# ScalarE's function tables loaded by hand in a five-block fp32 network, and the experts' relus one slot later

## The chip, the cores and the metric

One core of a Trainium2 chip runs the whole program in one launch. The metric is the time of one execution on the device in microseconds (us), given as the median of several runs. The engines are TensorE (PE; its weight loads are shown as PEld), VectorE (DVE), ScalarE (ACT), GpSimd (POOL) and SyncE (SP, which here issues the DMAs). ScalarE evaluates functions such as exp, ln, silu and gelu from a set of tables. An instruction ACT_TABLE_LOAD puts one set in place, and it stands in ScalarE's own stream of instructions. Functions such as relu, copy, abs and identity work with whatever set is in place.

## The reference

The input is x of shape (16, 128, 16, 16) in fp32, 16 images of 256 tokens with 128 channels. Seven layers follow each other, each added to its own input:

```
x = x + L0_conv(_ln_c(x))          # causal dilated convolution along the channels' time axis
t = t + L0_ffn(_ln_t(t))           # mixture of 8 experts, the best 2 by softmax; per expert relu(t w1 + b1) w2 + b2
x = x + L1_conv(...)               # Mamba: projection, silu, softplus, selective scan, gate, projection
x = x + L1_ffn(...)                # Haar wavelet, gelu on the low band
x = x + L2_conv(...)               # kernels made per image, two grouped convolutions
t = t + L2_ffn(...)                # fp8-rounded matmul
x = x + L3_conv(...)               # 8 experts, best 2: relu(t w1), relu(. w2), . w3
x = x + L3_ffn(...)                # Haar wavelet, gelu
```

The Mamba's softplus and its scan are the places where ScalarE's exp and ln are used most:

```
delta = jax.nn.softplus(dt @ W_dt.T + b_dt)
h = jnp.exp(d_t[:, :, None] * A) * h + (d_t * u_t)[:, :, None] * B_t[:, None, :]
y = jnp.einsum('nds,ns->nd', h, C_t)
```

## The kernel before

The tokens are cut into 8 chunks of 512 (two images each). Five blocks run one after the other: the first convolution, the *head* (layer 0's experts fused with layer 1's Mamba, `layer01`), layer 1's Haar network, layer 2's convolution, and the *tail* (layer 2's fp8 matmul, layer 3's experts and layer 3's Haar network, `layer23`).

The head runs in steps. Step c works at three chunks at once: the scans of chunk c, the projections, silu and softplus of chunk c+1, and the experts of chunk c+2. A step has 32 slots, u = 0 to 31, and in each slot every engine has a short list of what it does. The order on each engine is the order in which the code of `step` is written; engines meet by semaphores alone, and no engine overtakes within its own list. The middle steps 1 to 4 stand in a hardware loop of two steps each time round; steps -3 to 0 and 5 up to the last are written out.

In slot u ScalarE computes `decays(c, u + 1)` (L857): exp of delta times A, 128x510, which is a factor of the scan of unit u+1. VectorE makes the inflow (L714) and the scan itself (L721), 32 of them in a chunk; GpSimd multiplies each state with C (L589); TensorE sums these (L980). Two buffers hold the decays (`dec_bank`), so that ScalarE may run about one unit ahead of the scan. SyncE loads the lanes of delta from DRAM (L552), 256 loads of 512 KB in the run.

Between the decays ScalarE has these: silu (L827) in slot 16; softplus in two halves, `soft_parts` (relu and abs, L834, L835), `soft_exp` (exp and 1+x, L840, L842) and `soft_log` (Ln, L845), one half in slots 0 to 2 and the other in slots 18 to 20; copies out of PSUM (L850, L810, L819, L822, L866); the router's exp (L287) in slot 23; and `hide` (L875), the relu of one tile of an expert's hidden layer. `hide` is called in each even slot. TensorE's `up` (L1043) fills the one bank `h_bank` that hide(t) empties, so up(t+1) waits for hide(t); `down` (L1051) takes a pair of hidden tiles, and VectorE's `add_experts` (L739) adds what comes out to the residual stream.

The tail has steps of 8 expert slots e. In each slot ScalarE has `relu1` (L1850) of one expert and `relu2` (L1854); TensorE's first matmul of an expert (L1938) fills a bank that relu1 empties, so that of the next expert waits for this relu1; the second matmul (L1943) stands to relu2 in the same way, and the third (L1950) reads what relu2 wrote. In slot 6 ScalarE does the router's exp for the next chunk (L287), right ahead of the next relu1, and in slots 3 and 4 the gelu of the Haar network (L1863).

In the kernel before no table load is written in the code: a load stands ahead of an activation wherever the function that it needs is not in the set that is in place. As the order on ScalarE shows, exp and ln are taken there from two sets, so that each Ln is ringed by two loads.

Of the kernel before, what the change touches and what calls it, by code (L numbers as in the profile page):

```python
# [34 lines left out]
class Core:  # L35
# [56 lines left out]
    def clear_last_layer(self):  # L92

        if self.index > 0:
            self.nc.gpsimd.sem_clear(self.ranges[(self.index - 1) % 2])


class Norm:
# [334 lines left out]
def layer01(core):  # L433
# [12 lines left out]
    with ExitStack() as ctx:  # L446
# [77 lines left out]
        with nc.Block() as block:  # L524
# [273 lines left out]

            @block.scalar
            def _(act):  # L800
                def set_a():
                    act.wait_ge(a_loaded, 16 * S)
                    nc.scalar.activation(a_exp[:], a_log[:], ACT.Exp).then_inc(a_done, 1)
                    act.wait_ge(zero_set, 1)
# [17 lines left out]
                        nc.scalar.activation(uz[:, k, n, :], work.bank[:], ACT.Copy).then_inc(work.freed, 1)  # L822

                def silu(c, k):
                    for name in ("in2", "in3"):
                        have(act, name, c)
                    nc.scalar.activation(uz[:, k, :, :], uz[:, k, :, :], ACT.Silu).then_inc(silu_done, 1)  # L827

                def soft_parts(c, p):
                    f = 2 * c + p  # L830
# [46 lines left out]
                def step(c, k):  # L877
                    for u in range(UNITS):
                        if has(c) and u + 1 < UNITS:
                            decays(c, u + 1)  # L880
                        elif has(c, 1) and u + 1 == UNITS:
                            if before_first(c):
                                act.wait_ge(lanes_set, 8)
                                act.wait_ge(bank_zero, 2)
                            decays(c + 1, 0)
                        if u == 0 and has(c):
                            soft_parts(c, 1)
                        if u == 1 and has(c):
                            soft_exp(c, 1)
                        if u == 2 and has(c):  # L890
                            soft_log(c, 1)
                        if u in (3, 9, 20) and has(c):
                            copy_c(c, {3: 1, 9: 2, 20: 3}[u])
                        if u == 10 and has(c, 1):
                            columns(c + 1, 1 - k)
                        if u in (12, 13, 14, 15) and has(c, 1):
                            copy_uz(c + 1, 1 - k, u - 12)
                        if u == 11 and has(c, -1):
                            columns_y(c - 1)
                        if u == 19 and has(c, 3):  # L900
                            columns_f(c + 3, 1 - k)
                        if u == 16 and has(c, 1):
                            silu(c + 1, 1 - k)
                        if u == 18 and has(c, 1):
                            soft_parts(c + 1, 0)
                        if u == 19 and has(c, 1):
                            soft_exp(c + 1, 0)
                        if u == 20 and has(c, 1):
                            soft_log(c + 1, 0)
                        if u == 23 and has(c, 3):  # L910
                            router.exponentials(act, c + 3)
                        if u == 26 and has(c, 1):
                            copy_c(c + 1, 0)
                        if u == 29 and has(c, 3):
                            weight_rows(c + 3)
                        if u % 2 == 0 and u < 30 and has(c, 2):
                            hide(c + 2, u // 2 + 1)
                        if u == 30 and has(c, 3):
                            hide(c + 3, 0)

                loop_of_steps(act, step, {FIRST_STEP + 1: set_a})
# [190 lines left out]
def haar_ffn(core, layer, out=False):  # L1112
# [9 lines left out]
    with ExitStack() as ctx:  # L1122
# [15 lines left out]
        with nc.Block() as block:  # L1138
# [62 lines left out]
            @block.scalar  # L1201
            def _(act):
                core.wait_weights(act, layer)
                act.wait_ge(setup, 2)

                def columns(c, k):
                    act.wait_ge(sums_ready, c + 1)
                    nc.scalar.activation(pair_sum[:, k, :], sums[:, 0:TP], ACT.Copy).then_inc(sums_copied, 1)

                def gelu(c, k):  # L1210
                    for n in range(HC):
                        if n % 2 == 0:
                            act.wait_ge(h_ready, 2 * c + n // 2 + 1)
                        nc.scalar.activation(hidden[:, k, n, :], h_bank[k][n // 2][:, n % 2 * TP:(n % 2 + 1) * TP],
                                             ACT.Gelu, bias=fc1_b[:, n:n + 1]).then_inc(hidden_ready, 1)

                def first():
                    columns(0, 0)
                    gelu(0, 0)

                def step(c, k, more):
                    act.wait_ge(change_ready, c + 1)
                    nc.scalar.activation(change[:, k, :].rearrange("p (t two) -> p t two", two=2),
                                         down0[:, 0:TP].unsqueeze(2).to_broadcast([P, TP, 2]),
                                         ACT.Identity, bias=half_b2[:, 0:1], scale=0.5).then_inc(change_copied, 1)
                    if more:
                        columns(c + 1, 1 - k)
                        gelu(c + 1, 1 - k)

                steps(act, first, step)  # L1230
# [362 lines left out]
def layer23(core):  # L1593
# [12 lines left out]
    with ExitStack() as ctx:  # L1606
# [57 lines left out]
        with nc.Block() as block:  # L1664
# [171 lines left out]
            @block.scalar  # L1836
            def _(act):
                core.wait_weights(act, "l3f")

                def columns_q(c, k):  # L1840
                    act.wait_ge(q_turned, c + 1)
# [30 lines left out]
                def step(c, k):  # L1872
                    for e in range(E):
                        if e + 2 < E and has(c):
                            relu1(c, e + 2)
                        if e + 2 >= E and has(c, 1):
                            relu1(c + 1, e + 2 - E)
                        if e + 1 < E and has(c):
                            relu2(c, e + 1)
                        if e + 1 == E and has(c, 1):  # L1880
                            relu2(c + 1, 0)
                        if e == 2 and has(c, -1):
                            if isinstance(c, int) and c == 1:
                                act.wait_ge(w_up_set, 2)
                            columns_f(c - 1, 1 - k)
                        if e in (3, 4) and has(c, -1):
                            gelu(c - 1, 1 - k, e - 3)
                        if e == 4 and has(c, 1):
                            columns_x(c + 1, 1 - k)
                        if e == 6 and has(c, -1):  # L1890
                            copy_change(c - 1, 1 - k)
                        if e == 6 and has(c, 1):
                            router.exponentials(act, c + 1)
                        if e == 7 and has(c, 2):
                            columns_q(c + 2, k)

# [291 lines left out]
```

## Time and profile before

| | |
|---|---|
| median of 3 runs | 1314.57 us (1314.57 to 1316.65) |
| profiled execution | 1308.42 us |
| its span, first to last instruction | 1306.6 us |
| mean granted TensorE clock | 0.842 of full speed |
| busy: PE, DVE, ACT, POOL | 1019.2, 1010.9, 626.0, 520.5 us |
| the head's middle chunks | some 95 to 100 us each (403 to 502 us is chunk 2's) |
| the tail's middle chunks | some 28.6 us each |

The page of the profile has the busy time of each engine, and the groups of instructions by line, with their busy time, the mean time of one, and the idle time that the engine had ahead of them. "idle ... <- X" names what came last before an instruction started. The timeline's rows give the start in us, the length in us, the engine, the line and operation, and in square brackets the idle time ahead of the instruction with its releaser; rows with x2 or more put neighbours of the same kind together. A wait on an engine that is not the bound of its stage costs nothing.

### The profile page before, as it was taken

Reading aid. Unit: us, or ns where it says so; the run is one execution under the profiler, and the core shown is the slowest. Engines: PE = TensorE matmul, PEld = TensorE weight load, DVE = VectorE, ACT = ScalarE, POOL = GpSimd, SP = SyncE. Lnnn points to the kernel's source line nnn. Section 1 sums busy time; section 2 is a strip of 40 time slices with the busy share of each in tenths; the row PEclk is TensorE's granted clock in tenths of the full one; section 3 lists DMA queues with packets and bytes.
Section 4 is the critical chain, followed back from the end, with each engine's and each line's share of the span. In section 5 each row is a group of like instructions: output and inputs, shape, how many; then the busy total and the mean of one; then the engine's idle time right before and its main releaser. Section 6 shows DMA issues by size and latency. Waiting matters only on the chain. (4 is left out here: it accounts for less than half of the span.)

```text
span 1306.6 us, 16809 instructions
## 1 busy us (share of the span) xinstructions
PE 1019.2 (78%) x4346; PEld 588.4 (45%) x4346; DVE 1010.9 (77%) x2454; ACT 626.0 (48%) x991; POOL 520.5 (40%) x433
## 2 busy tenths in 40 slices
PE   5599877887787888878786473536967869999996
PEld 4355533443443443434442211114855536666665
DVE  5543589989989889998988977864567779788863
ACT  0034657555555555565575464322414325555553
POOL 1101265655645545655656656541141022222200
PEclk9789988888889787887989675656956969999998
DMA  5000587986977786977879779952000000000000
GB/s 191 4 2 1 132 208 174 210 196 166 212 184 177 176 195 167 214 179 194 206 173 228 197 181 240 240 131 89 0 1 0 1 1 1 9 9 8 16 9 17
DMA packets 50759, 154.80 MB, mean 118 GB/s; under 512 B 10370, under 2 KB 12260, under 8 KB 50428
## 3 DMA queue, kind: packets, MB, share of 16 engines
q1 hardware_dynamic: 45904, 149.84, 47.7%
q10 hardware_dynamic: 4780, 4.13, 1.0%
q8 instruction: 27, 0.44, 0.2%
q14 instruction: 48, 0.39, 0.1%
HBM read 143.46 MB, written 10.49 MB: 118 GB/s over the span
## 5 line engine op out<-in xcount | busy, mean ns | idle before, releaser
L589 POOL TENSOR_TENSOR l1c_read<-l1c_state,l1c_c 128x512 f32<-128x512 f32 x256 | 328.0, 1283 | 312.7 <-DVE l1c_state L721 304.9
L721 DVE TENSOR_TENSOR_SCAN l1c_state<-l_dec_bank,l1c_inflow 128x512 f32<-128x512 f32 x256 | 310.5, 1213 | 32.1 <-ACT l_dec_bank L857 31.9
L857 ACT ACTIVATE l_dec_bank<-l1c_lanes,l1c_a_neg 128x510 f32<-128x510 f32 x256 | 173.7, 685 | 143.3 <-DMA l1c_lanes<-scratch 73.5
L1051 PE MATMUL l_fy_bank<-w_l0f_w,l0f_hidden 128*128 128x128 f32 x1024 | 160.4, 305 | 60.1 <-DVE xt L739 60.0
L1051 PEld LDWEIGHTS l_fy_bank<-w_l0f_w,l0f_hidden 128*128 128x128 f32 x1024 | 141.3, 211 | 145.1 <-issue 87.5
L714 DVE TENSOR_TENSOR l1c_inflow<-l1c_lanes,l_b_bank 128x512 f32<-128x512 f32 x256 | 172.2, 673 | 28.3 <-DMA l1c_lanes<-scratch 20.3
L1043 PE MATMUL l_h_bank<-l0f_xc,w_l0f_w 128*128 128x512 f32 x256 | 157.6, 701 | 8.0 <-ACT l0f_hidden L875 8.0
L875 ACT ACTIVATE l0f_hidden<-l_h_bank,w_l0f_b 128x512 f32<-128x512 f32 x128 | 87.4, 682 | 118.1 <-PE l_h_bank L1043 117.5
L739 DVE SCALAR_TENSOR_TENSOR xt<-l_fy_bank,l0f_combine,xt 128x128 f32<-128x128 f32 (+1 forms) x256 | 75.7, 336 | 54.0 <-PE l_fy_bank L1051 53.8
L980 PE MATMUL l_y_bank<-l1c_read,l1c_fold 128*32 128x512 f32 x512 | 88.3, 770 | 31.7 <-POOL l1c_read L589 31.7
L1777 DVE SCALAR_TENSOR_TENSOR xt<-l_y_bank,l3c_combine,xt 128x128 f32<-128x128 f32 (+1 forms) x256 | 72.0, 344 | 41.4 <-PE l_y_bank L1950 40.0
L1950 PEld LDWEIGHTS l_y_bank<-w_l3c_w,l3c_hidden 128*128 128x128 f32 x512 | 66.1, 191 | 32.4 <-issue 17.7
L1938 PE MATMUL l_h_bank<-l3c_xc,w_l3c_w 128*128 128x512 f32 x128 | 68.9, 621 | 1.3 <-ACT l3c_hidden L1850 1.3
L1043 PEld LDWEIGHTS l_h_bank<-l0f_xc,w_l0f_w 128*128 128x128 f32 x256 | 45.8, 217 | 51.8 <-issue 37.2
L1950 PE MATMUL l_y_bank<-w_l3c_w,l3c_hidden 128*128 128x128 f32 x512 | 68.7, 277 | 0.0
L1854 ACT ACTIVATE l3c_hidden<-l_h_bank 128x512 f32<-128x512 f32 x64 | 38.2, 597 | 61.8 <-PE l_h_bank L1943 61.8
L1943 PE MATMUL l_h_bank<-l3c_hidden,w_l3c_w 128*128 128x512 f32 x128 | 66.4, 601 | 0.0
L1850 ACT ACTIVATE l3c_hidden<-l_h_bank 128x512 f32<-128x512 f32 x64 | 38.1, 595 | 33.2 <-PE l_h_bank L1938 33.2
L980 PEld LDWEIGHTS l_y_bank<-l1c_read,l1c_fold 128*32 128x32 f32 x512 | 11.2, 121 | 94.8 <-POOL l1c_read L589 56.3
L126 POOL TENSOR_TENSOR l3f_rstd<-l3f_vareps,minus_half 128x4 f32<-128x4 f32 x8 | 8.1, 1014 | 91.4 <-DVE l3f_vareps L120 91.4
L966 PE MATMUL l_b_bank<-l1c_uz,l1c_w_lanes 64*128 64x512 f32 x64 | 43.8, 770 | 0.4 <-DVE l1c_inflow L714 0.4
L970 PE MATMUL l_work_bank<-l1c_uz,l1c_w_lanes 64*128 64x512 f32 x64 | 43.3, 761 | 0.2 <-ACT l0f_xc L866 0.2
(264 smaller groups left out, 1702.2 us busy)
## 6 DMA issues: line engine op xcount, KB each, us to landing
l1c_lanes<-scratch SPq DMA_DIRECT2D x256, 512.0 KB, 6.3
scratch<-l1c_delta SPq DMA_DIRECT2D x16, 512.0 KB, 3.1
xt<-in_x SPq DMA_DIRECT2D x8, 256.0 KB, 5.9
w_l0f_w<-in_l0f_w ACTq DMA_DIRECT2D x2, 1024.0 KB
out<-xt SPq DMA_DIRECT2D x8, 256.0 KB, 2.0
w_l3c_w<-in_l3c_w SPq DMA_DIRECT2D x3, 512.0 KB, 4.4
w_l1f_fc<-in_l1f_fc ACTq DMA_DIRECT2D x2, 256.0 KB, 2.7
w_l2c_fuse<-in_l2c_fuse SPq DMA_DIRECT2D x2, 256.0 KB, 2.9
```

Of the source, the lines that this page charges most:

```text
L589: nc.gpsimd.tensor_tensor(read[:, u % READS, :], state[:, u % STATES, :], c_all[:, group(u) % 2, :], ALU.mult).then_inc(read_done, 1)
L714: nc.vector.tensor_tensor(inflow[:, u % DEEP, :], lanes[:, u % RING, 1, :], b_bank[group(u) % 2][:], ALU.mult).then_inc(inflow_ready, 1)
L721: nc.vector.tensor_tensor_scan(state[:, u % STATES, :], dec_bank[u % 2][:], inflow[:, u % DEEP, :], 0.0, ALU.mult, ALU.add).then_inc(state ...
L739: nc.vector.scalar_tensor_tensor(tile, fy_bank[:, i * P:(i + 1) * P], router.combine[:, k, i, e:e + 1], tile, ALU.mult, ALU.add).then_inc( ...
L857: nc.scalar.activation(images(dec_bank[u % 2][:]), images(lanes[:, u % RING, 0, :]), ACT.Exp, scale=a_neg[:, j:j + 1]).then_inc(decay_read ...
L875: nc.scalar.activation(hidden[:, t % 4, :], h_bank[:], ACT.Relu, bias=w["l0f_b1"][:, e, f:f + 1]).then_inc(hidden_ready, 1)
L980: mm = nc.tensor.matmul(y_bank[QUART * i:QUART * i + QUART, :], fold[:, quad, :, :], read[:, (BURST * b + i) % READS, :], start=False, sto ...
L1043: nc.tensor.matmul(h_bank[:], w["l0f_w1"][:, e, f * P:(f + 1) * P], fxc[:, k, :], start=True, stop=True).then_inc(h_ready, 1)
L1051: mm = nc.tensor.matmul(fy_bank[:, i * P:(i + 1) * P], hidden[:, (FT * e + f) % 4, i * P:(i + 1) * P], w["l0f_w2"][:, e, f, :], start=(f = ...
L1777: nc.vector.scalar_tensor_tensor(tile, y_bank[e % 2][:, i * P:(i + 1) * P], router.combine[:, k, i, e:e + 1], tile, ALU.mult, ALU.add).the ...
L1938: nc.tensor.matmul(h1[:], w["l3c_w1"][:, e, :], xc[:, k, :], start=True, stop=True).then_inc(h1_ready, 1)
L1950: mm = nc.tensor.matmul(y_bank[e % 2][:, i * P:(i + 1) * P], hidden2[:, e % 2, i * P:(i + 1) * P], w["l3c_w3"][:, e, :], start=True, stop= ...
```

## The change

A helper `load_set` writes a table load by hand into ScalarE's stream. Three sets are named by number: one for gelu, one that has both exp and ln, one for silu. Since one load by hand drops all loads that were put in by themselves, every block gets its own:

- Head: the set for exp and ln is loaded once at the start; `silu` loads the silu set ahead of itself and the exp and ln set right behind itself. No load stands around Ln any more.
- Head: `hide` moves from the even slots to the odd ones, from slot u = 2j to u = 2j + 1, behind the decays of that slot; the first tile of the next chunk moves from slot 30 to 31.
- Layer 1's Haar network and the tail: the gelu set is loaded at the block's start. In the tail the exp and ln set is loaded ahead of the router's exp and the gelu set right behind it, in slot 6; before, the second of these two loads stood in slot 3 of the next step ahead of the gelu that needs it.

```diff
+GELU_SET, EXP_LN_SET, SILU_SET = 10, 6, 18
+
+def load_set(nc, number):
+
+    nc.scalar.add_instruction(mybir.InstLoadActFuncSet(name=nc.get_next_instruction_name(), act_func_set_id=number))
...
             @block.scalar
             def _(act):
+                load_set(nc, EXP_LN_SET)
+
                 def set_a():
...
                 def silu(c, k):
+                    load_set(nc, SILU_SET)
                     for name in ("in2", "in3"):
                         have(act, name, c)
                     nc.scalar.activation(uz[:, k, :, :], uz[:, k, :, :], ACT.Silu).then_inc(silu_done, 1)
+                    load_set(nc, EXP_LN_SET)
...
-                        if u % 2 == 0 and u < 30 and has(c, 2):
+                        if u % 2 == 1 and u < 31 and has(c, 2):
                             hide(c + 2, u // 2 + 1)
-                        if u == 30 and has(c, 3):
+                        if u == 31 and has(c, 3):
                             hide(c + 3, 0)
...
                 core.wait_weights(act, layer)
+                load_set(nc, GELU_SET)
                 act.wait_ge(setup, 2)
...
                 core.wait_weights(act, "l3f")
+                load_set(nc, GELU_SET)
...
                         if e == 6 and has(c, 1):
+                            load_set(nc, EXP_LN_SET)
                             router.exponentials(act, c + 1)
+                            load_set(nc, GELU_SET)
```

The order on ScalarE in the head's loop, slots 19 to 22 of a step, in the kernel before (the names: l1c_log is the Ln, l_dec_bank the decays, l0f_hidden a hide, l1c_c a copy):

```order
L840 ACTIVATE l1c_soft<-l1c_soft 128x512
L842 ACTIVATE l1c_one<-l1c_soft,ones 128x512
L140 REGISTER_ALU
L857 ACTIVATE l_dec_bank<-l1c_lanes,l1c_a_neg 128x2x255
L850 ACTIVATE l1c_c<-l_work_bank 128x512
L845 ACT_TABLE_LOAD
L845 ACTIVATE l1c_log<-l1c_soft,ones 128x512
L874 REGISTER_ALU
L875 ACTIVATE l0f_hidden<-l_h_bank,w_l0f_b 128x512
L140 REGISTER_ALU
L857 ACT_TABLE_LOAD
L857 ACTIVATE l_dec_bank<-l1c_lanes,l1c_a_neg 128x2x255
```

The same place on ScalarE in the changed kernel (its lines are 8 to 14 higher; L869 is decays, L887 hide, L857 the Ln):

```order
L852 ACTIVATE l1c_soft<-l1c_soft 128x512
L854 ACTIVATE l1c_one<-l1c_soft,ones 128x512
L886 REGISTER_ALU
L887 ACTIVATE l0f_hidden<-l_h_bank,w_l0f_b 128x512
L148 REGISTER_ALU
L869 ACTIVATE l_dec_bank<-l1c_lanes,l1c_a_neg 128x2x255
L862 ACTIVATE l1c_c<-l_work_bank 128x512
L857 ACTIVATE l1c_log<-l1c_soft,ones 128x512
L148 REGISTER_ALU
L869 ACTIVATE l_dec_bank<-l1c_lanes,l1c_a_neg 128x2x255
L886 REGISTER_ALU
L887 ACTIVATE l0f_hidden<-l_h_bank,w_l0f_b 128x512
```

Both loads around the Ln are gone, and the hide that stood between the Ln and the next decays now stands behind these decays; the hide of the slot before it has come down to the row behind l1c_one.

The order on ScalarE in the tail, slots 5 and 6 of a step, in the kernel before (l3f_change is a copy out of PSUM, l3c_expd the router's exp, l3c_hidden relu1 and relu2 in turn):

```order
L1854 ACTIVATE l3c_hidden<-l_h_bank 128x512
L1868 ACTIVATE l3f_change<-l_b_bank,l3f_half_b 128x512
L287 ACT_TABLE_LOAD
L287 ACTIVATE l3c_expd<-l3c_shifted 128x32
L1850 ACTIVATE l3c_hidden<-l_h_bank 128x512
L1854 ACTIVATE l3c_hidden<-l_h_bank 128x512
```

And in the changed kernel, where L103 is the line of load_set, L295 the router's exp, L1864 relu1 and L1868 relu2:

```order
L1868 ACTIVATE l3c_hidden<-l_h_bank 128x512
L1882 ACTIVATE l3f_change<-l_b_bank,l3f_half_b 128x512
L103 ACT_TABLE_LOAD
L295 ACTIVATE l3c_expd<-l3c_shifted 128x32
L103 ACT_TABLE_LOAD
L1864 ACTIVATE l3c_hidden<-l_h_bank 128x512
L1868 ACTIVATE l3c_hidden<-l_h_bank 128x512
```

A second load now stands between the router's exp and the next relu1; the load that stood ahead of the gelu in slot 3 is no longer there.

## Rows read from the trace of the kernel before

**Rows 1.** The page, its span and its busy times by engine.

```profile
span 1306.6 us, 16809 instructions
PE 1019.2 (78%) x4346; PEld 588.4 (45%) x4346; DVE 1010.9 (77%) x2454; ACT 626.0 (48%) x991; POOL 520.5 (40%) x433
```

**Rows 2.** Stretches: window, us, busy PE PEld DVE ACT POOL, clock, DMA share, GB/s.

```profile
403.00:502.00 99.00, 76.84 (x318) 37.48 (x316) 86.74 (x155) 55.12 (x81) 53.24 (x43) 0.88 0.76 181
1149.00:1178.00 29.00, 28.86 (x150) 19.73 (x148) 23.90 (x94) 16.20 (x29) 6.68 (x6) 1.00 0.03 10
```

**Rows 3.** The list of waits: engine, line, releaser: us in total, times, longest.

```profile
ACT l0f_hidden L875 <- PE l_h_bank L1043: 117.5, 70, 5.5
PE l_fy_bank L1051 <- DVE xt L739: 60.0, 30, 4.5
DVE l1c_state L721 <- ACT l_dec_bank L857: 31.9, 26, 2.8
...
PE l_h_bank L1043 <- ACT l0f_hidden L875: 8.0, 10, 2.5
```

**Rows 4.** Groups by line on ScalarE: the table loads with their mean ns.

```profile
L857 ACT ACT_TABLE_LOAD x22 | 28.2, 1283 | 0.4
...
L845 ACT ACT_TABLE_LOAD x16 | 20.5, 1283 | 0.3
...
L1863 ACT ACT_TABLE_LOAD x7 | 9.0, 1283 | 0.1
```

**Rows 5.** Timeline of ScalarE around the second Ln of chunk 2.

```profile
499.43 1.28 ACT L845 ACT_TABLE_LOAD   x1
500.73 0.72 ACT L845 ACTIVATE l1c_log<-l1c_soft,ones 128x512 f32<-128x512 f32 x1
501.36 0.67 ACT L875 ACTIVATE l0f_hidden<-l_h_bank,w_l0f_b 128x512 f32<-128x512 f32 x1
502.04 1.28 ACT L857 ACT_TABLE_LOAD   x1
503.34 1.30 ACT L857 ACTIVATE l_dec_bank<-l1c_lanes,l1c_a_neg 128x510 f32<-128x510 f32 x2
```

**Rows 6.** Timeline of VectorE: scans that waited for decays, in five places.

```profile
309.94 1.22 DVE L721 TENSOR_TENSOR_SCAN l1c_state<-l_dec_bank,l1c_inflow 128x512 f32<-128x512 f32 x1 [1.76 <-ACT l_dec_bank L857]
...
473.36 1.22 DVE L721 TENSOR_TENSOR_SCAN l1c_state<-l_dec_bank,l1c_inflow 128x512 f32<-128x512 f32 x1 [0.92 <-ACT l_dec_bank L857]
...
596.97 1.22 DVE L721 TENSOR_TENSOR_SCAN l1c_state<-l_dec_bank,l1c_inflow 128x512 f32<-128x512 f32 x1 [1.76 <-ACT l_dec_bank L857]
...
679.47 1.22 DVE L721 TENSOR_TENSOR_SCAN l1c_state<-l_dec_bank,l1c_inflow 128x512 f32<-128x512 f32 x1 [2.41 <-ACT l_dec_bank L857]
...
777.20 1.22 DVE L721 TENSOR_TENSOR_SCAN l1c_state<-l_dec_bank,l1c_inflow 128x512 f32<-128x512 f32 x1 [2.23 <-ACT l_dec_bank L857]
```

**Rows 7.** Timeline of TensorE: a transpose of chunk 3's input.

```profile
468.44 0.47 PE L938 MATMUL l_work_bank<-w_const_ident,l1c_xn 128*128 128x128 f32 x1 [5.99 <-POOL l1c_xn L582]
```

**Rows 8.** Timeline of ScalarE in the tail, chunk 2's slots 6 and 3.

```profile
1147.91 0.23 ACT L287 ACTIVATE l3c_expd<-l3c_shifted 128x32 f32<-128x32 f32 x1
1148.05 0.58 ACT L1850 ACTIVATE l3c_hidden<-l_h_bank 128x512 f32<-128x512 f32 x1
...
1162.05 1.28 ACT L1863 ACT_TABLE_LOAD   x1
```

**Rows 9.** The chain of waits in the tail: start, us, what.

```profile
1149.15 0.91 PE l_h_bank L1938 x2
```

**Rows 10.** Timeline of TensorE in the tail, behind chunk 0's router exp.

```profile
1091.78 1.12 PE L1938 MATMUL l_h_bank<-l3c_xc,w_l3c_w 128*128 128x512 f32 x2 [0.66 <-ACT l3c_hidden L1850]
```

**Rows 11.** Timeline of TensorE in the head: a matmul group after a long wait.

```profile
409.50 2.08 PE L1051 MATMUL l_fy_bank<-w_l0f_w,l0f_hidden 128*128 128x128 f32 x8 [3.93 <-DVE xt L739]
...
413.98 1.16 PE L1051 MATMUL l_fy_bank<-w_l0f_w,l0f_hidden 128*128 128x128 f32 x8
```

## The prediction

> **What bounds the kernel now.** I read the page first, then the busy times by stretch, the list of waits, the groups by line on ScalarE, and last the timelines at the places that the change touches. The page says that TensorE is busy 78% and VectorE 77% of the span of 1306.6 us, ScalarE only 48% [rows 1]. Such averages hide that the two stages with many table loads have different limits. In the head, a step of 99 us has VectorE busy for 86.74 and TensorE for 76.84 us; in the tail, TensorE is busy for 28.86 of 29 us [rows 2]. So in the head a table load counts only where VectorE waits behind it, and in the tail wherever it makes TensorE wait at all, since there is no slack there to win a delay back.
>
> The list of waits says how often this happens in the head: VectorE's scans waited 26 times for decays, 31.9 us in all [rows 3]. That is the most that a quicker ScalarE could give there, and it has to be sorted by what ScalarE was doing each time.
>
> **The head's loads.** A load takes 1283 ns. The 16 loads ahead of Ln go, and with them 16 of the 22 ahead of the next decays; the other loads ahead of decays belong to silu, mostly, and stay as the load behind it [rows 4]. In the timeline of the second Ln of a chunk ScalarE runs load, Ln, hide, load, decays without a gap, from 499.43 to 503.34 [rows 5]. The scan of that unit started at about 504.06, after 1.76 us of idleness. Chunks 1 to 4 show the same wait of 1.76 us at the same slot; the first and the last of the four are shown [rows 6]. Without the loads ScalarE is 2 x 1.28 = 2.56 us earlier there, and the hide that stood between Ln and decays is now behind the decays, while another hide (0.67) comes in ahead. So decays come about 2.5 us earlier, more than the scan had waited: all of 1.76 goes, four times, 7.04 us. What is late next is VectorE itself, which goes from inflow to scan without a stop.
>
> Chunk 6 has no experts and no hide there; its scan at 777.20 waited 2.23 us [rows 6], behind two loads of 2.56 us. All of it goes: 2.23 us. After this place the last chunk waits for its lanes; what they wait for (the scale of delta on GpSimd behind the scans) comes as much earlier, so I count the gain as kept. Its bounds are 0 and 2.23.
>
> In chunk 5 the scan at 679.47 waited 2.41 us [rows 6], but behind silu with its two loads, which the change keeps: 0, between -0.3 and +0.3. In slots 12 and 14 of each chunk the scan waits 0.92 us or so (473.36 is one of them, [rows 6]) behind copies of the projection, where no load stands. Moving hide away lets the decays go some 0.6 us earlier, but VectorE's next adds and ScalarE's copies hang on a chain that starts at TensorE's transpose, which waited 5.99 us for GpSimd [rows 7]. I take 0; the bounds are 0 and 2 x 0.6 in 6 chunks, 7.2 us of gain. The written-out steps ahead of the first scan lose four loads, and get each hide later: 0, between -0.5 and +0.5. The load at the head's start lies in front of any work.
>
> **The hides a slot later.** A slot is about 99/32 = 3.1 us. ScalarE stood idle 117.5 us in 70 hides because it had come to them before TensorE had filled the bank, that is 1.7 us each; TensorE waited for a hide only 10 times, 8.0 us [rows 3]. So a hide that is called 3.1 us later is done some 1.4 us later than now, not 3.1, and TensorE's next matmul may be as much late. Of this TensorE has cover: it waited 60.0 us for VectorE's adds alone [rows 3], and the head leaves it 22 us of each 99 idle [rows 2]. And the decays behind a hide no longer wait for TensorE. I take 0. If the cover fails, VectorE's add waits for TensorE; that is the third rival.
>
> The head's sum: -7.04 - 2.23 = -9.3 us, between 0 and -17.
>
> **Layer 1's Haar network and the tail's start.** The gelu load at a block's start lies where ScalarE waits for its first data: 0, between -1.3 and 0.
>
> **The tail's loads.** Here the change takes a load out at one place and puts one in at another. The load that goes is that ahead of gelu, at 1162.05 in chunk 2; seven of them, 9.0 us [rows 8, 4]. TensorE is busy all through this stretch [rows 2], so it was hidden and its going gives nothing. The load that is put in stands behind the router's exp, ahead of relu1, which empties the bank that TensorE's L1938 wants next. In chunk 2 the exp started at 1147.91 and took 0.23, and relu1 ran from 1148.05 for 0.58, to 1148.63 [rows 8]; the chain of waits has L1938 from 1149.15 [rows 9]. So relu1 was ready half a microsecond ahead. With the load, ScalarE has 1147.91 + 0.23 + 1.28 + 0.03 = 1149.45, relu1 is done at 1150.03, and TensorE can go on 0.04 later at 1150.07: it stands still for 0.92 us by the chain's row. By the start that TensorE's own record gives for this group (it overlaps the one before by 0.17) it is 1.09. I take 1.05, and this comes back in chunks 1 to 6: 6 x 1.05 = 6.3.
>
> Chunk 0 shows what TensorE does when relu1 is late: there the exp itself waited for its data, and L1938 at 1091.78 came 0.66 us late behind relu1 [rows 10]. The load ahead of this exp was hidden in that wait, but the one behind it is not: all of 1.28 and the gap, 1.4. The first router exp of the tail falls in a time when TensorE waits for other things: 0.2, at most 1.3. What follows is bound by TensorE up to the end, so nothing takes a delay back. The tail's sum: 6.3 + 1.4 + 0.2 = +7.9 us, between 5.5 + 1.3 = 6.8 and 6.5 + 1.4 + 1.3 = 9.2 if TensorE is held as worked out.
>
> The Trainium skill ("ScalarE: Activation LUTs", What ACT_TABLE_LOAD costs) states that a switch costs the load and a drain of about 1380 ns on top, 2.66 us. The trace doesn't bear this out for this kernel: the hide ahead of a load ends at 502.03, the load starts at 502.04, and the next exp starts 0.02 after the load's end [rows 5]. By the page the tail's eight new loads would cost some 11 us more, an estimate, and the sum would be near +10 instead of -1.4, since the head's gain is bounded by the waits that go.
>
> **The sum.** -9.3 + 7.9 = -1.4 us. Against the profiled execution of 1308.42 us (span 1306.6 and 1.8 around it) that is about 1307.0; the median of the runs is 1314.57, 6 us above the profiled one, and I subtract the same from it: 1313.2 us. About 0.2%, 2.6 us, is what a measurement of this kernel can tell from no change, so the forecast is no change that can be told.
>
> **The rivals.**
>
> First, faster: the tail's load costs nothing. For it speaks that the exp's result and relu1 are small and that ScalarE has 12.8 of 29 us free; against it, that relu1's margin is 0.5 us for a load of 1.28, and that chunk 0 shows TensorE waiting at this very place. Time: 1314.6 - 9.3 = 1305.3.
>
> Second, faster: the head gains more than the waits behind Ln, since the hides no longer stand ahead of the decays. If half of the 7.2 us of slots 12 and 14 comes on top, 1313.2 - 3.6 = 1309.6.
>
> Third, slower: the hides take the head's gain away. Each hide is done up to 1.4 us later, TensorE's down (L1051) and up (L1043) with it, and VectorE's adds come to wait for TensorE where the scans waited for ScalarE. With 15 hides in a step it decides from 1.76/15 = 0.12 us per hide that reaches VectorE; from there on the head gains nothing, and the tail's 7.9 us stand alone: 1322.5. For it speaks how tightly TensorE and ScalarE hand the one bank to and fro; against it TensorE's 22 us of slack in a step, and that its waits for hides are 8.0 us against 117.5 the other way [rows 3].
>
> Fourth, slower: a stall in the tail costs more than its length. After a wait of 3.93 us TensorE took 2.08 us for eight matmuls that take 1.16 soon after [rows 11], which is the lower of its two clock levels, 1.2 instead of 2.4 GHz, for a while. If each of the eight stalls brought that 0.9 us, the tail would cost 7 more: 1320. Against it: after the wait of 0.66 us at 1091.78 two matmuls took 1.12, no more than two others elsewhere in the tail, and the granted clock stays at 1.00 there [rows 2, 10].
>
> **How the numbers follow.** The forecast has 0.55, the first rival 0.14, the second 0.09, the third 0.15, the fourth 0.07. The forecast's own range is 1313.2 with 3 us to either side (the tail's bounds, chunk 6, the prologue): of its 0.55 I give 0.12 to faster by over 2.6 us, 0.39 to the same, 0.04 to slower. Faster: 0.12 + 0.14 + 0.09 = 0.35; slower: 0.04 + 0.15 + 0.07 = 0.26; same 0.39. The range reaches from the first rival's 1305 to 1322, where the third begins.
>
> **What would show it.** In the profile of the changed kernel: ScalarE has 35 loads; the scans at slot 22 of chunks 1 to 4 have no wait for decays, and a step of the head is about 1.8 us shorter, 97.2 for the 99. The list of waits has a new row, TensorE's L1938 for relu1, eight times and some 8 us; a tail's step is about 1 us longer, 29.6 for the 28.6. The row of TensorE waiting for hides stays below some 15 us. The forecast is wrong if the head's steps are shorter by more than 3 us or not at all, if the tail's step doesn't grow, or if matmuls of the tail are slower by more than a tenth behind the new waits.

## The result

The changed kernel took 1302.22 us, the median of 7 runs (1300.42 to 1311.47), against 1316.26 us for the kernel before in 7 runs beside it: the ratio of the mean times is 0.991, with a 95% interval of 0.9886 to 0.9933. A second set of 12 runs, taken later beside the experiments, gave 1308.6 us (1301.04 to 1315.49) and a ratio of 0.9962 (0.9933 to 0.999). Both lie below 1; all 19 runs of the changed kernel have a mean of 1306.3 us, all 46 of the kernel before 1313.7 us, so that the change is worth some 7 us. The forecast was 1313.2 us, 1.4 less than the kernel before, within 1305 to 1322: the result lies outside, on the fast side.

The traces say the same as the mean. The span fell from 1306.6 to 1299.4 us, and in a second pair of traces from 1307.9 to 1301.5 us. Here are the page's span and busy times after:

```profile
span 1299.4 us, 16779 instructions
PE 1013.6 (78%) x4346; PEld 587.8 (45%) x4346; DVE 1008.9 (78%) x2454; ACT 587.5 (45%) x962; POOL 521.8 (40%) x433
```

ScalarE did 29 instructions less, which are the 29 loads, and VectorE is 2.0 us less busy though it does the same work [rows 1]. This second number turned out to be the one to follow.

Where the 7.2 us come from is best seen by three landmarks, read off the timelines: VectorE's first and last scan, the first exp of the tail's router, and TensorE's last instruction.

| stretch | before, us | after, us | difference |
|---|---|---|---|
| head, first to last scan start | 716.4 | 700.1 | -16.3 |
| last scan to the tail's first router exp | 194.8 | 195.8 | +1.0 |
| from there to TensorE's last group | 236.8 | 244.9 | +8.1 |

So the tail cost what was forecast (7.9) and the head gave 16.3 us, where 9.3 were forecast.

The list of waits after, with the rows that answer to those of before [rows 3] and the new row of the tail (engine, line, releaser: us in total, times, longest):

```profile
ACT l0f_hidden L887 <- PE l_h_bank L1055: 50.3, 34, 4.2
...
PE l_h_bank L1055 <- ACT l0f_hidden L887: 19.6, 28, 2.7
...
DVE l1c_state L729 <- ACT l_dec_bank L869: 9.0, 13, 2.4
...
PE l_h_bank L1954 <- ACT l3c_hidden L1864: 8.7, 8, 2.1
```

The scans' waits for decays fell from 31.9 to 9.0 us. The last row is the tail's stall: TensorE's first expert matmul waits for relu1 eight times, 8.7 us; before it was 1.3 us in 2 waits. TensorE's waits for hides went up from 8.0 to 19.6 us.

ScalarE's timeline around the second Ln of chunk 3 answers to [rows 5]. (By the scans' starts, chunk 3 runs from 437.2 to 531.2 us in the kernel before, so [rows 5] show this place in chunk 3, not chunk 2 as their heading says, and the window of 403 to 502 us covers the end of chunk 2 and two thirds of chunk 3.)

```profile
491.17 0.68 ACT L869 ACTIVATE l_dec_bank<-l1c_lanes,l1c_a_neg 128x510 f32<-128x510 f32 x1
491.78 0.58 ACT L862 ACTIVATE l1c_c<-l_work_bank 128x512 f32<-128x512 f32 x1
492.26 0.71 ACT L857 ACTIVATE l1c_log<-l1c_soft,ones 128x512 f32<-128x512 f32 x1
492.87 0.68 ACT L869 ACTIVATE l_dec_bank<-l1c_lanes,l1c_a_neg 128x510 f32<-128x510 f32 x1
493.48 0.68 ACT L887 ACTIVATE l0f_hidden<-l_h_bank,w_l0f_b 128x512 f32<-128x512 f32 x1
```

From the copy to the decays behind the Ln it is now 1.1 us; in [rows 5] load, Ln, hide and load alone took 3.9. The scan behind it, at 494.59, has no wait at all.

In the tail, ScalarE and then TensorE, behind the router's exp of the chunk whose exp started at 1135.46:

```profile
1135.46 0.23 ACT L295 ACTIVATE l3c_expd<-l3c_shifted 128x32 f32<-128x32 f32 x1
1135.71 1.28 ACT L103 ACT_TABLE_LOAD   x1
1137.00 0.60 ACT L1864 ACTIVATE l3c_hidden<-l_h_bank 128x512 f32<-128x512 f32 x1
```

```profile
1137.65 1.12 PE L1954 MATMUL l_h_bank<-l3c_xc,w_l3c_w 128*128 128x512 f32 x2 [0.96 <-ACT l3c_hidden L1864]
```

The load takes 1.28 us with 0.02 ahead of it and 0.01 behind it, and TensorE stands still for 0.96 us, in a stretch in which it has nothing else to lose.

### The profile page after: what moved, and what is told of

Its sections match the earlier page's. It is cut to its first block and busy times, and to the rows that moved or that the text cites. A ratio compares the mean times of both kernels' runs of the same rounds, so it can differ in the third digit from the quotient of the medians.

```text
span 1299.4 us, 16779 instructions
## 1 busy us (share of the span) xinstructions
PE 1013.6 (78%) x4346; PEld 587.8 (45%) x4346; DVE 1008.9 (78%) x2454; ACT 587.5 (45%) x962; POOL 521.8 (40%) x433
## 5 line engine op out<-in xcount | busy, mean ns | idle before, releaser
L869 ACT ACTIVATE l_dec_bank<-l1c_lanes,l1c_a_neg 128x510 f32<-128x510 f32 x256 | 175.9, 688 | 208.0 <-DMA l1c_lanes<-scratch 107.0
L1063 PE MATMUL l_fy_bank<-w_l0f_w,l0f_hidden 128*128 128x128 f32 x1024 | 157.6, 302 | 43.3 <-DVE xt L747 43.2
L1055 PE MATMUL l_h_bank<-l0f_xc,w_l0f_w 128*128 128x512 f32 x256 | 158.4, 704 | 19.8 <-ACT l0f_hidden L887 19.6
L887 ACT ACTIVATE l0f_hidden<-l_h_bank,w_l0f_b 128x512 f32<-128x512 f32 x128 | 86.7, 677 | 50.4 <-PE l_h_bank L1055 50.3
L1868 ACT ACTIVATE l3c_hidden<-l_h_bank 128x512 f32<-128x512 f32 x64 | 38.2, 596 | 67.3 <-PE l_h_bank L1959 67.3
L1864 ACT ACTIVATE l3c_hidden<-l_h_bank 128x512 f32<-128x512 f32 x64 | 38.2, 597 | 33.0 <-PE l_h_bank L1954 32.8
L1002 PE MATMUL l_work_bank<-l1c_w_out_lanes,l1c_gated 128*128 128x128 f32 x128 | 27.9, 406 | 22.2 <-DVE l1c_gated L696 22.2
```

Source lines behind the costliest of these rows:

```text
L869: nc.scalar.activation(images(dec_bank[u % 2][:]), images(lanes[:, u % RING, 0, :]), ACT.Exp, scale=a_neg[:, j:j + 1]).then_inc(decay_read ...
L887: nc.scalar.activation(hidden[:, t % 4, :], h_bank[:], ACT.Relu, bias=w["l0f_b1"][:, e, f:f + 1]).then_inc(hidden_ready, 1)
L1055: nc.tensor.matmul(h_bank[:], w["l0f_w1"][:, e, f * P:(f + 1) * P], fxc[:, k, :], start=True, stop=True).then_inc(h_ready, 1)
L1063: mm = nc.tensor.matmul(fy_bank[:, i * P:(i + 1) * P], hidden[:, (FT * e + f) % 4, i * P:(i + 1) * P], w["l0f_w2"][:, e, f, :], start=(f = ...
```

## The experiments

**What the head's gain is made of.** For each unit of each chunk I took the interval from one scan's start to the next, for every trace. For the kernel before they repeat from one execution to the other to 0.1 us nearly everywhere; for the changed kernel most do, but some 20 of 255 differ by 0.3 to 2.2 us. The kernels differ in a few slots. The intervals that matter here, for chunks 0 to 6, in us:

| kernel | scan 21 to 22 | scan 22 to 23 |
|---|---|---|
| before | 2.9, 4.1, 4.1, 4.1, 4.1, 2.4, 4.6 | 5.4, 5.4, 5.4, 5.4, 5.4, 2.2, 1.7 |
| before, second trace | 2.9, 4.1, 4.1, 4.1, 4.1, 2.4, 4.6 | 5.4, 5.4, 5.4, 5.4, 5.4, 2.2, 1.7 |
| before with the hides in odd slots | 4.5, 4.2, 4.2, 4.2, 4.2, 3.1, 4.6 | 5.4, 5.4, 5.4, 5.4, 5.4, 2.2, 1.7 |
| changed | 2.3, 2.3, 2.3, 2.3, 2.3, 2.3, 2.3 | 4.4, 5.5, 4.4, 4.4, 5.5, 2.2, 1.8 |
| changed, second trace | 2.3, 2.3, 2.3, 2.3, 2.3, 2.3, 2.3 | 4.4, 4.4, 4.4, 4.4, 4.4, 2.2, 1.9 |
| changed with the hides in even slots | 2.3, 2.3, 2.3, 2.3, 2.3, 2.3, 2.3 | 4.4, 4.4, 4.4, 4.4, 4.4, 2.2, 1.9 |

The first column is the wait that the forecast removed. The second is a gain that it doesn't have: in chunks 0 to 4 the interval behind it is 1.0 us shorter too, except in chunks 1 and 4 of the first trace, which are looked at below. The first three experiments find out which part of the change gives what.

**The kernel before, unchanged, a second time.**

> The kernel before, unchanged, for a second trace of it. The first was taken from an execution of 1308.4 us, while its timed runs lie at 1312 to 1317. If the difference is chance in how matmuls are clocked and how VectorE and GpSimd meet, a second trace shows the waits of VectorE for decays with the same 1.76 us in chunks 1 to 4, and differs elsewhere by some us (a step of the tail still 28.6). If the first trace was of an untypical execution in the head itself, the head's scans span more than the 718 us that they do there.

Measured: 1309.65 us, span 1307.9. The waits are the same (table), a step of the tail is 28.6 us, and the head takes 716.7 us. So the first trace was not of an untypical head; the kernel's runs just spread, 1307.9 to 1320.4 us in 22 of them.

**Only the hides moved.** The edit, in the kernel before:

```diff
-                        if u % 2 == 0 and u < 30 and has(c, 2):
+                        if u % 2 == 1 and u < 31 and has(c, 2):
                             hide(c + 2, u // 2 + 1)
-                        if u == 30 and has(c, 3):
+                        if u == 31 and has(c, 3):
                             hide(c + 3, 0)
```

> The kernel before with hide in the odd slots and nothing else. If only the loads around Ln count, the wait of 1.76 us at slot 22 shrinks by the 0.6 us that the hide took between the two loads, the waits of slots 12 and 14 turn into waits for TensorE, and the time is 0 to 4 us shorter than before. If moving the hides is what gave the part of the head's gain that the forecast doesn't have (16 us measured in the trace, 9.3 forecast), it is 6 to 10 us shorter. If later hides cost, it is longer.

Measured: 1318.99 us, ratio 1.0046 (1.0024 to 1.0068): slower by some 5 us. The expected gain of slot 22 didn't come (4.2 for 4.1), and the price is read from the list of waits:

```profile
DVE xt L739 <- PE l_fy_bank L1051: 61.4, 42, 5.9
...
ACT l0f_hidden L875 <- PE l_h_bank L1043: 49.7, 36, 4.2
...
PE l_h_bank L1043 <- ACT l0f_hidden L875: 42.9, 32, 3.4
...
DVE l1c_state L721 <- ACT l_dec_bank L857: 24.9, 19, 2.8
```

The row of the adds in the kernel before:

```profile
DVE xt L739 <- PE l_fy_bank L1051: 53.8, 38, 5.9
```

TensorE waits 42.9 us for hides in place of 8.0. The scans' waits for decays fall by 7.0 us, and the adds' waits for TensorE rise by 7.6: this is the exchange that the third rival named. So the hides' move by itself gives none of the gain. The head is 2.6 us longer in the trace (719.0 for 716.4). In chunks 0 and 5 the scan of slot 22 waits longer for decays, and its interval grows by 1.6 and 0.7 us; the other changes cancel. The rest of the 7.2 us by which this trace's span is longer (1313.8 for 1306.6) lies outside the stretch of the scans, and where it comes from was not shown.

**Only the loads gone.** The changed kernel with the four lines of the edit above turned back:

> The changed kernel with hide back in the even slots. If only the loads count, the head keeps the gain at slot 22 in chunks 1 to 4 and 6 (two loads of 1.28 us go for waits of 1.76 and 2.23), and it is within 4 us of the changed kernel, about 1302 to 1306. If the hides gave the unforeseen part, it is 6 to 10 us slower than the changed kernel, 1308 to 1312.

Measured: 1304.78 us, ratio 0.9942 (0.9918 to 0.9966). That is not told apart from the changed kernel (0.991 and 0.9962). Its head takes 699.1 us in the trace, that of the changed kernel 700.1 and, in the second trace, 703.0. Against the first trace of the kernel before its head is 17.3 us shorter: 10.3 in the table's first column, 5.0 in the second and 2.3 in a stretch of chunk 6 that is looked at below, with 0.3 lost elsewhere. The head's whole gain is the loads', in both columns of the table; once they are gone, the place of the hides is worth nothing that could be measured. The scans wait for decays 20.5 us in all here and 9.0 in the changed kernel, and the heads are equally long: a shorter row in the list of waits is not yet a shorter time.

**Why the interval behind the scan got shorter.** In slot 22 VectorE does the router's first comparison (L313, 128x256) 0.2 us behind the scan. In the kernel before, the same instruction took 0.41 us in the prologue and 1.40 us in each chunk of the middle. Its row by line, before (operation, count, shortest/median/longest in ns):

```profile
L313 DVE TENSOR_TENSOR l0f_beats<-l0f_logits x8: 414/1402/1404, 55.9 to 598.4; 128x256 f32<-128x256 f32 x8
```

What GpSimd did at that moment, in chunk 3, and the comparison on VectorE, before:

```profile
502.43 1.26 POOL L596 TENSOR_TENSOR l1c_relu<-l1c_relu,l1c_log 128x512 f32<-128x512 f32 x1
505.36 1.26 POOL L589 TENSOR_TENSOR l1c_read<-l1c_state,l1c_c 128x512 f32<-128x512 f32 x1 [1.67 <-DVE l1c_state L721]
```

```profile
505.50 1.40 DVE L313 TENSOR_TENSOR l0f_beats<-l0f_logits 128x256 f32<-128x256 f32 x1
```

And the same place after:

```profile
494.80 1.26 POOL L604 TENSOR_TENSOR l1c_relu<-l1c_relu,l1c_log 128x512 f32<-128x512 f32 x1
496.02 1.53 POOL L597 TENSOR_TENSOR l1c_read<-l1c_state,l1c_c 128x512 f32<-128x512 f32 x1
```

```profile
494.59 1.21 DVE L729 TENSOR_TENSOR_SCAN l1c_state<-l_dec_bank,l1c_inflow 128x512 f32<-128x512 f32 x1
...
496.02 0.41 DVE L321 TENSOR_TENSOR l0f_beats<-l0f_logits 128x256 f32<-128x256 f32 x1
```

Before, GpSimd had long added the Ln (L596) while the scan still waited for its decays; when the scan ended, GpSimd was free, began its product at once, and VectorE's comparison, 0.14 us behind, ran until GpSimd was through. After, the scan doesn't wait, GpSimd is still at the sum (L604) when the scan ends, and comes to its product only as the comparison starts: now VectorE takes 0.41 us, and GpSimd's product 1.53 in place of 1.26. By these rows one of the two engines waits for the other, the one that came later. To see whether GpSimd is the cause and not the scan or the broadcast read, I took GpSimd away from there.

**GpSimd quiet in slot 22.** In the kernel before, with both of GpSimd's operations of that slot cut to 8 of 512 columns (so that the state's product of unit 22, and delta's first half from chunk 1 on, are not computed in full):

```diff
+                    n = 8 if u == 22 else CTOK
-                    nc.gpsimd.tensor_tensor(read[:, u % READS, :], state[:, u % STATES, :], c_all[:, group(u) % 2, :], ALU.mult
-                                            ).then_inc(read_done, 1)
+                    nc.gpsimd.tensor_tensor(read[:, u % READS, 0:n], state[:, u % STATES, 0:n], c_all[:, group(u) % 2, 0:n],
+                                            ALU.mult).then_inc(read_done, 1)
...
+                    n = CTOK if p or isinstance(c, int) and c <= 0 else 8
-                    nc.gpsimd.tensor_tensor(delta, relu[:], one[:], ALU.subtract).then_inc(delta_ready, 1)
+                    nc.gpsimd.tensor_tensor(delta[:, 0:n], relu[:, 0:n], one[:, 0:n], ALU.subtract).then_inc(delta_ready, 1)
```

> The kernel before, in which GpSimd's product of unit 22 and the half softplus difference of slot 22 are done for 8 columns in place of 512, so that GpSimd is nearly idle while VectorE does the router's comparison (L313). If L313's 1.40 us come from GpSimd working at the same time, it takes 0.42 us here in all chunks, and the interval from scan 22 to 23 is 4.4 us at most in place of 5.4. If they come from something else (the scan ahead of it, the broadcast read), they stay at 1.40. The wait of 1.76 us ahead of scan 22 stays.

Measured, VectorE behind scan 22 of chunk 3, and the comparison's row by line:

```profile
502.57 1.22 DVE L723 TENSOR_TENSOR_SCAN l1c_state<-l_dec_bank,l1c_inflow 128x512 f32<-128x512 f32 x1 [1.76 <-ACT l_dec_bank L859]
...
504.02 0.41 DVE L313 TENSOR_TENSOR l0f_beats<-l0f_logits 128x256 f32<-128x256 f32 x1
504.46 0.19 DVE L316 TENSOR_TENSOR l0f_shifted<-l0f_logits,l0f_top 128x32 f32<-128x32 f32 x1
```

```profile
L313 DVE TENSOR_TENSOR l0f_beats<-l0f_logits x8: 415/416/417, 56.8 to 595.8; 128x256 f32<-128x256 f32 x8
```

All eight comparisons take 0.42 us, and the next one (L316), 1.13 us before, takes 0.19. The interval from scan 22 to 23 is 3.4 us, while the wait of 1.76 ahead of scan 22 stays; the head takes 708.9 us in place of 716.4. So the 1.40 us were GpSimd's doing. The same meeting explains the 5.5 us of chunks 1 and 4 in the first trace after: there a later comparison (L327) came behind GpSimd's next operation and took 1.53 us in place of 0.41. In chunk 4, on GpSimd and on VectorE:

```profile
589.83 1.26 POOL L611 TENSOR_TENSOR l1c_delta<-l1c_relu,l1c_one 128x512 f32<-128x512 f32 x1
```

```profile
589.84 1.53 DVE L327 TENSOR_TENSOR l0f_beats<-l0f_beats,w_const_lower 128x256 f32<-128x256 f32 x1
```

The Trainium skill states this rule ("SBUF — State Buffer", SBUF: two separate sides): an operation of VectorE with two inputs in SBUF and one of GpSimd that reads SBUF take an exclusive lock, whichever starts first keeps it for the whole instruction, and the other stands still. The trace agrees to within 0.14 us, with 1.40 and 0.41 us for one instruction, and 1.53 and 1.26 for GpSimd's: the comparison ended 0.13 us, and GpSimd's product 0.14 us, sooner than if each had begun only at the other's end.

**The tail's load put back.** The changed kernel with this edit:

```diff
+                        if e == 3 and has(c, -1):
+                            load_set(nc, GELU_SET)
                         if e in (3, 4) and has(c, -1):
                             gelu(c - 1, 1 - k, e - 3)
...
                             load_set(nc, EXP_LN_SET)
                             router.exponentials(act, c + 1)
-                            load_set(nc, GELU_SET)
```

> The changed kernel with the tail's gelu set loaded in slot 3 ahead of the gelu, as before, and no longer behind the router's exp. If the load behind the exp stops TensorE by about 1 us in each chunk, this gives back some 8 us: 1294, a step of the tail 28.6 us, and TensorE's waits of L1938's counterpart for relu1 fall from 8.7 to about 1.3 us. If the tail's steps are longer for another reason (clock, the added load at the block's start), it stays at 1302.

Measured: 1298.38 us, ratio 0.9879 (0.9849 to 0.9908); that is 4 us above the 1294 expected. The tail's intervals from one router exp to the next are 28.03, 28.88, 28.56 and so on, to 0.1 us those of the kernel before; in the changed kernel they are 29.25, 30.04, 29.73. From the first router exp to TensorE's last group it is 237.0 us, where the changed kernel has 244.9 and the kernel before 236.8. TensorE's waits for relu1 are 1.3 us again:

```profile
PE l_h_bank L1955 <- ACT l3c_hidden L1864: 1.3, 2, 0.7
```

So the tail's +8.1 us is this one load in this one place. The span of this run's profiled execution (1299.9 us) is still no shorter than the changed kernel's, for another reason:

**What the runs spread by.** That execution lost in chunk 6 of the head what the tail had won. From scan 11 to scan 18 of that chunk there are no experts; ScalarE's copies wait for TensorE, and the decays and scans stand behind them. This stretch in the changed kernel and in the one with the tail's load put back has these rows (window, us, busy PE PEld DVE ACT POOL, granted clock, DMA share, GB/s):

```profile
734.65:752.64 17.99, 12.59 (x40) 4.27 (x36) 13.25 (x16) 13.09 (x19) 8.88 (x7) 0.88 0.80 192
```

```profile
734.34:759.15 24.81, 20.07 (x39) 7.04 (x36) 13.31 (x16) 13.10 (x19) 8.87 (x7) 0.50 0.52 140
```

The heads are the same code, the same instructions are done, and VectorE, ScalarE and GpSimd are as busy. Only TensorE's are longer, at a granted clock of 0.50 of full speed, the lower level (1.2 GHz), against 0.88. It costs 6.8 us. All nine traces fall in line: 18.0 us at a granted clock of 0.88 (two traces), 19.9 to 20.3 at 0.75 or 0.76 (five), 22.1 at 0.65 and 24.8 at 0.50. The kernel before has 20.3 and 20.1 in its two traces, the changed one 18.0 and 20.0. So of the difference of 16.3 us in the head between the first two traces, 2.3 go with the clock. As the changed kernel's second trace doesn't have them, I count them as chance, though no trace of the kernel before shows 18.0.

The second trace of the changed kernel shows the clock at two more places. In chunk 2, VectorE's adds waited for a group of TensorE's that took 2.04 us (VectorE, then TensorE):

```profile
335.27 0.61 DVE L747 SCALAR_TENSOR_TENSOR xt<-l_fy_bank,l0f_combine,xt 128x128 f32 x2 [2.13 <-PE l_fy_bank L1063]
```

```profile
333.09 2.04 PE L1063 MATMUL l_fy_bank<-w_l0f_w,l0f_hidden 128*128 128x128 f32 x8
```

The granted clock was 0.66 from that chunk's first scan to the next, and 0.50 ahead of it; in the first trace it was 1.00 there, and there was no such wait. The same happens in slot 4 of chunk 3, with a wait of 1.93 us at 0.55. The two intervals are 2.2 and 2.0 us longer than in the first trace.

**The changed kernel a second time, and both repairs.** The second kernel of these has the tail's load in slot 3 and the hides in the even slots, with both edits as above.

> The changed kernel once more, beside the other runs of this call and with a second trace. Its lower quarter of times should be 1300 to 1302 again, its median 1301 to 1305; in the trace the interval from scan 21 to 22 is 2.3 us in chunks 1 to 4 in place of 4.1, and that from 22 to 23 is 4.4 or 5.5 in place of 5.4, as it falls. Chunk 6 takes 82 us if TensorE's clock is high in its slots 11 to 18, and up to 90 if it is low.

Measured: 1308.6 us, ratio 0.9962 (0.9933 to 0.999). The four lowest times are 1301.04 to 1303.39, up to 1.4 us above what was expected, and the median is 4 us above, since seven of the 12 runs lie at 1307 to 1316. The intervals are those of the table, with 4.4 us in all five chunks this time, and chunk 6 takes 84.1 us, with its middle stretch at 20.0.

> The changed kernel without Ln's loads, but with hide in the even slots and the tail's gelu load in slot 3. If hide's place is worth nothing once the loads are gone, it is equal to the run that had only the gelu load put back (median 1298, fastest 1292). If the later hides help, it is 2 to 3 us slower than that; if they cost as they did with the loads in place, 5 us faster.

Measured: 1296.81 us (1293.64 to 1302.47), ratio 0.9879 (0.9847 to 0.991). It is equal to the run with only the tail's load put back. So no worth of the hides' place can be measured once the loads around Ln are gone, and either of these kernels, about 1.2% below the kernel before, is the faster one beside the changed kernel, which is 0.9 and 0.4% below in its two sets.

## Why the prediction was wrong

**The tail: right.** Forecast +7.9 us, by 1.05 us in each of chunks 1 to 6, 1.4 in chunk 0 and 0.2 at its start; measured +8.1, by +1.17 for chunks 1 to 5, +1.22 for chunk 0, +0.4 at the start and +0.6 in the last. TensorE's waits for relu1, where some 8 us were forecast, are 8.7 us in 8. The rival by which the load would be hidden fell with the run that put it back, and so did the one by which each stall costs more than its length: behind the new wait two matmuls take 1.12 us, as in [rows 10], at a granted clock of 1.00. The estimate by a drain behind each load fell too; there are 0.01 to 0.02 us on either side of it.

**The waits at slot 22: right.** Of [rows 6], the 1.76 us of chunks 1 to 4 and the 2.23 of chunk 6 went whole. The wait of 2.41 us behind silu's loads in chunk 5 is still 2.41.

**Slots 12 and 14: right, within its bounds.** The forecast had the decays come earlier and the gain given back by VectorE's adds, at nothing in sum. The adds before, in chunk 3:

```profile
475.19 0.61 DVE L739 SCALAR_TENSOR_TENSOR xt<-l_fy_bank,l0f_combine,xt 128x128 f32 x2 [0.61 <-PE l_fy_bank L1051]
...
480.69 0.61 DVE L739 SCALAR_TENSOR_TENSOR xt<-l_fy_bank,l0f_combine,xt 128x128 f32 x2 [0.44 <-PE l_fy_bank L1051]
```

After, in the same chunk:

```profile
465.38 1.22 DVE L729 TENSOR_TENSOR_SCAN l1c_state<-l_dec_bank,l1c_inflow 128x512 f32<-128x512 f32 x1 [0.20 <-ACT l_dec_bank L869]
467.56 0.61 DVE L747 SCALAR_TENSOR_TENSOR xt<-l_fy_bank,l0f_combine,xt 128x128 f32 x2 [0.96 <-PE l_fy_bank L1063]
...
473.07 0.61 DVE L747 SCALAR_TENSOR_TENSOR xt<-l_fy_bank,l0f_combine,xt 128x128 f32 x2 [1.22 <-PE l_fy_bank L1063]
```

The scan's 0.92 us [rows 6] became 0.20, and the adds, which had waited 0.6 and 0.4 us, wait 0.96 and 1.22 for TensorE. Over slots 11 to 14 of chunks 0 to 5 the sum is -1.0 us in the first pair of traces and -2.7 in the second.

**What failed is the step behind slot 22.** The prediction asked what is late next once the scan no longer waits, and answered "VectorE itself, which goes from inflow to scan without a stop". With that it took the durations of VectorE's instructions as fixed. One of them, the comparison right behind the scan, was not: it stood behind GpSimd for 1.0 us in each of five chunks, and the removed wait was what had let GpSimd get in front. The term that was missing is 5 x 1.0 us; the first trace shows 2.7 of it, since two chunks met GpSimd at the next comparison instead, the second trace 4.9. It could have been seen in the trace of the kernel before, where one instruction of one shape has two durations, 414 and 1402 ns.

**The step from the trace to the median failed too.** The forecast put the median 6.2 us above the profiled execution, because the median of the kernel before's first three runs lay there (1314.57 and 1308.42). In the first set of the changed kernel the median is only 1.0 us above the profiled execution (1302.22 and 1301.25), in the second set 5.2 (1308.6 and 1303.36). Of the 11.0 us by which the first set's median lies below the forecast, 5.8 are in the profiled execution and 5.2 are this difference, which says where the runs of a set fell and nothing of the change.

**Smaller misses.** Chunk 0 was counted with no gain; its interval at slot 22 went from 2.9 to 2.3. TensorE's waits for hides were to stay below some 15 us and are 19.6. A step of the head was to be 1.8 us shorter, and more than 3 was named as a sign of being wrong: chunks 1 to 4 are 2.1, 3.6, 2.8 and 1.0 us shorter, 2.4 in the mean, and 2.4 in the second pair of traces. And the head's stretch in chunk 6 was 2.3 us shorter by the clock, which was no step of the prediction. The sum by the traces: -10.3 at slot 22 in all chunks, -2.7 behind it, -2.3 by the clock, -1.0 elsewhere in the head make -16.3; +1.0 between the head and the tail, which isn't explained and lies within what these stretches differ by among the traces (194.8 to 197.2), and +8.1 in the tail make -7.2. In the second pair of traces the head gives 13.7 us: -10.3, -4.9, -0.1 and +1.6, with the two waits at a lower clock in the last term.

**The range.** It reached down to 1305, where the tail's load would have cost nothing and the head would have given 9.3 us. A head that gives more than its waits was only in the second rival, for slots 12 and 14, which gave 1.0 us in the first pair of traces. The first set's 1302.22 lies 2.8 us below the range, the second set's 1308.6 inside it. It is inside by where its runs fell, and not because the sum held: its trace, too, has a head that gave 13.7 us.

What stays open: the medians of the two sets differ by 6 us for one and the same kernel. Chunk 6 alone can differ by 6.8 us with the clock, and two other places by some 4, but that this is what parts the two sets was not shown, since only one execution of each has a trace. Nor was it shown why the granted clock differs between executions.

## What to carry to other kernels

Take off the path of a bound engine what makes it wait, but then look who else was waiting beside it: a wait that goes also changes who of two engines comes first at the next place, and with two inputs of VectorE's in SBUF, as here, the later of VectorE and GpSimd stands still. A line whose instructions of one shape have two durations in a trace marks such a place, and belongs in the sum, whichever way it goes: in the prologue the change took one comparison from 0.41 to 1.30 us.

A table load took 1.28 us here wherever it stood, and nothing more. So it is put where the engine that waits for ScalarE has more than that in hand: here ahead of the gelu, not ahead of the relu that empties TensorE's bank.

Where a kernel's runs spread by 1%, compare intervals inside the trace before medians; most repeated to 0.1 us here, while medians of the same kernel differed by 6. Take a second trace of the changed kernel too, as the intervals that don't repeat show what is not the change's doing.

## What the runs showed of the hardware

VectorE's 128x256 comparison with GpSimd's 128x512 product started 0.14 us ahead took 1.40 us in place of 0.41; started at the same moment, it took 0.41 and GpSimd's product 1.53 in place of 1.26. A 128x32 subtraction behind it took 1.13 us beside GpSimd and 0.19 without. The scans, one of whose inputs comes from PSUM, took 1.19 to 1.23 us throughout, with GpSimd busy or not.
